# Packed loads, one pool of eight PSUM banks, four z and gate homes, and a new order and engine split in a Flamingo block

### What is the reference?

```python
# x, ctx: (16, 256, 512) f32; 32 heads of 8 channels, so 4 heads on each core
def attention(k, v, q, ssm_kernel, D):          # k = v = ctx, q = layernorm(x)
    kv = einsum('bhil,bhjl->bijhl', k, v)       # all 8x8 products of a head
    y = causal_convolution(kv, ssm_kernel)      # along l, by fft, length 512
    out = y + kv * D
    return einsum('bijhl,bhil->bjhl', out, q)

def ffn(x, gate_up, down):                      # fp4 weights, a scale per 128 inputs
    gate, up = split(x @ dequant(gate_up).T)    # 512 -> 2 * 1408
    y = (silu(gate) * up) @ dequant(down).T     # 1408 -> 512
    return y / sqrt(mean(y * y) + 1e-6)

x = x + tanh(g_xattn) * attention(ctx, ctx, layernorm(x), ssm_kernel, D)
x = x + tanh(g_ffn) * ffn(layernorm(x), gate_up, down)
```

### What was edited?

- Loads: x, columns and taps of a head come in one transfer (`rest`), for head 0 in two (`first`, `front`), in host-made layouts; the identity and the mirror are made on GpSimd. TensorE runs 26 matmuls on ones at the start.
- PSUM is one pool of eight banks with a bank number for every use; `z` and `silu_g` get four homes, `pair32` gets four (one per head), `q_rows` and `xn_rows` two.
- `z` is laid out with unit stride. No sum is left on TensorE: 7 blocks are summed on GpSimd, 9 on VectorE by one `tensor_reduce` each.
- Row statistics are all on VectorE, `make_q` all on ScalarE, the skip is added to the taps on GpSimd for three heads. Of the 66 gate rescales VectorE has 17 (28 before), of the down rescales ScalarE has 16 (11 before). VectorE gets 6 of the high and 6 of the low parts of h.
- At the end each head's output is turned and squared in two halves, with heads in the order 1, 0, 3, 2.
- The whole order of the work (`PLACES`) is new.

```diff
-PAIR_HOMES = 2
-PE_SUMS = {(0, 2), (0, 3), (1, 3), (2, 0), (3, 3)}
-POOL_SUMS = {(0, 0), (0, 1), (1, 0), (1, 1), (1, 2), (2, 1), (2, 2), (2, 3), (3, 0), (3, 1), (3, 2)}
-DVE_PAIRS = {(0, 1), (1, 1), (2, 0)}
-ACT_STATS = {1, 2, 3}
-ACT_NORMS = {1}
+PAIR_HOMES = 4
+Z_HOMES = 4
+GATE_HOMES = 4
+ONES_RUNS = 26
+DVE_PAIRS = {(0, 0), (0, 1)}
+DVE_HALFPAIRS = {(0, 0), (0, 1)}
+DVE_SKIPS = {(0,)}
+ACT_Q = {(0,), (1,), (2,), (3,)}
+ACT_NORMS = {(0,), (1,)}
+POOL_SUMS = {(1, 0), (1, 1), (2, 0), (2, 1), (2, 3), (3, 0), (3, 1)}
...
-    "conv": [[[9], [16, 21], [25, 27, 31], [34, 39, 41, 44]], ...
+    "conv": [[[14], [19, 25], [26, 36, 38], [56, 57, 58, 59]], ...
...
+CONV_BANKS = [2, 4, 2, 0, 2, 4, 0, 4, 0, 2, 4, 2, 0, 4, 2, 4]
+PAIR_BANKS = [6, 7, 0, 1, 2, 3, 7, 4, 5, 0, 6, 1, 3, 2, 7, 6, 0, 1, 3, 6, 0, 1]
...
-        z = sb("z", [P, 2, 2, SLOTS_Z * HALF, 2], F32)
+        z = sb("z", [P, Z_HOMES, 2, TERMS, HALF], F32)
-        silu_g = sb("silu_g", [P, 2, COLS], F32)
+        silu_g = sb("silu_g", [P, GATE_HOMES, COLS], F32)
...
-            load_columns(0)
-            load_rows(0)
-            load_taps(0)
-            sp.dma_start(mirrored[:, :], mirror).then_inc(mirror_in, 16)
-            sp.dma_start(skip[:, :], skips).then_inc(skips_in, 16)
-            sp.dma_start(ident[:, :], identity).then_inc(ident_in, 16)
...
+            sp.dma_start(loaded[:, 0, C_WIDE + L:WIDE], first).then_inc(first_in, 16)
+            sp.dma_start(loaded[:, 0, 0:C_WIDE + L], front).then_inc(front_in, 16)
+            for head in range(1, HEADS):
+                sp.dma_start(loaded[:, head, 0:C_WIDE + 2 * L], rest[:, head - 1, :]).then_inc(rest_in[head], 16)
...
+            def warm():
+
+                pe.wait_ge(ones_made, 1)
+                for _ in range(ONES_RUNS):
+                    pe.matmul(banks[:, ONES_BANK, 0:P], ones[:, :], ones[:, :], start=True, stop=True)
...
             def turn_block(head, n):
...
-                if (head, n) in PE_SUMS:
-                    pe.wait_ge(z_filled, (head * LB + n + 1) * 3)
-                    terms = [(s, w) for s in range(SLOTS_Z) for w in range(2) if (s, w) != (SLOTS_Z - 1, 1)]
-                    for at, (s, w) in enumerate(terms):
-                        mm = pe.matmul(block, z[:, n % 2, w, s * HALF:s * HALF + HALF, :].rearrange("p c g -> p (c g)"),
-                                       ident[:, :],
-                                       start=(at == 0), stop=(at == len(terms) - 1), is_transpose=True)
...
+                await_sum(pe, head, n)
+                pe.transpose(attended(head)[:, n * P:n * P + P], o_cols[:, head % 2, n, :],
+                             ident[:, :]).then_inc(block_turned, 1)
...
             def sum_terms(head, n):                                  # VectorE
...
-                dve.tensor_reduce(o_cols[:, head % 2, n, :].rearrange("p (c g) -> p g c", g=2),
-                                  z[:, n % 2].rearrange("p w (s c) g -> p g c s w", s=SLOTS_Z), AX_XY,
-                                  ALU.add).then_inc(o_ready, 1)
+                dve.tensor_reduce(o_cols[:, head % 2, n, :].rearrange("p (g c) -> p g c", g=2),
+                                  z[:, m % Z_HOMES].rearrange("p g s c -> p g c s"), AX_X, ALU.add).then_inc(o_ready, 1)
```

More of the change, by code:

```diff
@@ L142 @@
[L142 to L169, removed]
+def turns(stage, kept=lambda what: True):
+    return {what: n + 1 for n, what in enumerate([what for _, _, s, what in PLAN if s == stage and kept(what)])}
@@ new lines @@
+SKIPPED = [turns("add_skip", lambda what: (what in DVE_SKIPS) == dve) for dve in (False, True)]
+QUERIED = [turns("make_q", lambda what: (what in ACT_Q) == act) for act in (False, True)]
+NORMED = [turns("normalise", lambda what: (what in ACT_NORMS) == act) for act in (False, True)]
+SUMMED = turns("sum", lambda what: what not in POOL_SUMS)
+POOLED = {}
+for what in turns("sum", lambda what: what in POOL_SUMS):
+    POOLED[what] = (max(POOLED.values()) if POOLED else 0) + (5 if what in POOL_HALVED else 4)
@@ new lines @@
+HIGHS = [turns("h_high", lambda what: what in on) for on in (ACT_HIGH, POOL_HIGH, DVE_HIGH)]
+LOWS = [turns("h_low", lambda what: (what in DVE_LOW) == dve) for dve in (False, True)]
+DOWNS = turns("down")
+DOWN_SCALED = [turns("scale_down", lambda what: (what in ACT_DOWN) == act) for act in (False, True)]
+TAKEN = [turns("take_y", lambda what: (what in ACT_TAKES) == act) for act in (False, True)]
+TURNED_Y = turns("turn_y")
+SQUARED_Y = turns("square_y")
+FIRST_Y = turns("y_first")
+Y_SCALED = turns("y_scalars")
@@ new lines @@
+FINISHED = turns("finish")
+SKIP_TILES = turns("skip_tile")
+BANK_USES = {"conv": lambda head, n, b: ("conv", head * LB + n, CONV_BANKS, 2) if b == 0 else None,
+             "gate_up": lambda p, u, k: ("pair", p * IC + u, PAIR_BANKS, 1) if k == 0 else None,
+             "turn_q": lambda head: ("q", head, Q_BANKS, 1),
+             "turn_x": lambda head: ("x", head, X_BANKS, 1),
+             "turn_block": lambda head, n: ("attention", head, ATTENTION_BANKS, 1) if n == 0 else None,
+             "down": lambda p, j, c: ("y", 2 * p + j, Y_BANKS, 1) if c == 0 else None,
+             "turn_y": lambda head, j: ("turned", head, TURNED_BANKS, 2) if j == 0 else None,
+             "peaks_turn": lambda: ("peaks", 0, [PEAKS_BANK], 1)}
@@ new lines @@
+LEFT_BY, holder = {}, {}
+for _, _, stage, what in PLAN:
+    use = BANK_USES[stage](*what) if stage in BANK_USES else None
+    if use:
+        kind, at, homes, wide = use
+        used = range(homes[at], homes[at] + wide)
+        LEFT_BY[kind, at] = sorted({holder[bank] for bank in used if bank in holder})
+        holder.update({bank: (kind, at) for bank in used})
+ROW_STATS = {(stage, what[0]): n + 1 for n, (stage, what) in enumerate(
+    [(stage, what) for _, _, stage, what in PLAN if stage in ("stats", "square2")])}
@@ L173 @@
 STEP_OPS = 8
+ZEROED = 5
+X_SCALE = 2.0 ** 8
 def gate_words(batch):
@@ L185, in wait, with flamingo_block @@
         eng.wait_ge(sem, count)
-def flamingo_block(nc, x, ctx, gates, taps, skips, mirror, gu_packed, all_scales, dn_packed, identity, out):
+def flamingo_block(nc, first, front, rest, gu_packed, all_scales, dn_packed, out):
     with ExitStack() as es:
@@ L295, in flamingo_block, with conv_home, y_bank @@
-        stored = sem("stored")
-        z_zeroed = sem("z_zeroed")
-        zeroed, w_small, tanh_done = sem("zeroed"), sem("w_small"), sem("tanh_done")
-        bits_done, w_placed = sem("bits_done"), sem("w_placed")
+        banks = ps("banks", [P, 8, 512])
+        def conv_home(head, n):
+            at = CONV_BANKS[head * LB + n]
+            return banks[:, at:at + 2, :]
+        def pair_bank(i):
+            return banks[:, PAIR_BANKS[i], :]
+        def y_bank(p, j):
+            return banks[:, Y_BANKS[2 * p + j], :]
@@ new lines, in turned_y, with q_bank, attended, x_bank @@
+        def turned_y(head):
+            return banks[:, TURNED_BANKS[head]:TURNED_BANKS[head] + 2, 0:COLS]
+        def q_bank(head):
+            return banks[:, Q_BANKS[head], :]
+        def attended(head):
+            return banks[:, ATTENTION_BANKS[head], :]
+        def x_bank(head):
+            return banks[:, X_BANKS[head], :]
+        peaks_wide_row, peaks_wide_col = banks[0:32, PEAKS_BANK, 0:P], banks[:, PEAKS_BANK, P:P + 32]
+        first_in, front_in, scales_in, dn_loaded = sem("first_in"), sem("front_in"), sem("scales_in"), sem("dn_loaded")
@@ L330, in spread, with await_high, await_low, await_sum @@
             return bass.AP(tensor=ap.tensor, offset=ap.offset, ap=[a[0], a[1], [step, count], a[2]])
+        def await_high(eng, p, u):
+            by = [(p, u) in on for on in (ACT_HIGH, POOL_HIGH, DVE_HIGH)].index(True)
+            eng.wait_ge(h_hi[by], HIGHS[by][p, u])
+        def await_low(eng, p, u):
+            by = (p, u) in DVE_LOW
+            eng.wait_ge(h_lo[by], LOWS[by][p, u])
+        def await_sum(eng, head, n):
+            if (head, n) in POOL_SUMS:
+                eng.wait_ge(pool_added, POOLED[head, n])
+            else:
+                eng.wait_ge(o_ready, SUMMED[head, n])
+        def await_x(eng, head):
+            if head == 0:
+                eng.wait_ge(first_in, 16)
+            else:
+                eng.wait_ge(rest_in[head], 16)
+        def await_columns(eng, head):
+            if head == 0:
+                eng.wait_ge(front_in, 16)
+            else:
+                eng.wait_ge(rest_in[head], 16)
         block = es.enter_context(nc.Block())
@@ L375, in _ @@
             sp.dma_start(packed_dn[:, :], dn_packed).then_inc(dn_loaded, 16)
-            for head in range(HEADS):
+            for head, in FINISHED:
                 store(head)
@@ new lines, in make_q @@
+            def make_q(head):
+                at = QUERIED[1][head,]
+                act.wait_ge(mean_done, ROW_STATS["stats", head])
+                act.activation(small(head, NEG), small(head, MEAN), ACT.Copy, scale=-1.0).then_inc(q_affine, 1)
```

(112 more changed lines are left out.)

722 lines of the change are left out of this document (358 added, 364 removed), and 14 rows, old and new, of the table PLACES.

### What does the profiler show before the change?

One profiled execution on the slowest core, in us unless ns is written; L12 is line 12 of the kernel. 1 busy time (PEld: TensorE's weight loads), 2 busy tenths in 40 slices (PEclk: granted clock), 3 DMA queues, 4 the chain that ended last, 5 costly groups with the idle time before them and its releaser, 6 DMA issues. The chain is left out here.

```text
span 140.7 us, 2406 instructions; the slowest of 8 cores (136.4 to 140.7 us)
## 1 busy us (share of the span) xinstructions
PE 116.8 (83%) x794; PEld 94.2 (67%) x794; DVE 115.1 (82%) x222; ACT 74.3 (53%) x186; POOL 84.0 (60%) x121
## 2 busy tenths in 40 slices
PE   0049799499997999899779999999999999999520
PEld 0037576378765687677559978877888888887310
DVE  0686859986899999999797798989879896898922
ACT  4255365710252331116238968897795779898230
POOL 6666499619999598898896155046334340456550
PEclk9999999959999999999999999999999999999995
DMA  4789999600000000000000000000000000000033
GB/s 105 176 195 225 281 267 216 235 6 2 5 0 2 0 0 2 0 5 0 0 0 0 5 0 2 0 5 0 0 0 0 5 2 0 5 0 0 37 112 149
DMA packets 3467, 7.19 MB, mean 51 GB/s; under 512 B 768, under 2 KB 1024, under 8 KB 3328
## 3 DMA queue, kind: packets, MB, share of 16 engines
q1 hardware_dynamic: 3456, 7.05, 19.0%
HBM read 6.00 MB, written 1.05 MB: 50 GB/s over the span
## 5 line engine op out<-in xcount | busy, mean ns | idle before, releaser
L451 PE MATMUL conv_b<-pair,t_in 128*128 128x288 f32 x96 | 28.1, 434 | 0.6 <-DVE z L900 0.6
L451 PE MATMUL conv_a<-pair,t_in 128*128 128x288 f32 x64 | 19.4, 443 | 10.2 <-DVE t_in L829 9.1
L483 PE MATMUL gate_up<-xn_cols,w_gu 128*128 128x256 f16 x192 | 27.7, 273 | 0.0
L749 POOL TENSOR_TENSOR pool_sums<-z 128x512 f32<-128x512 f32 x11 | 17.4, 1580 | 8.5 <-DVE z L900 8.0
L483 PE MATMUL conv_b<-xn_cols,w_gu 128*128 128x256 f16 x160 | 22.2, 272 | 0.3
L451 PEld LDWEIGHTS conv_b<-pair,t_in 128*128 128x128 f32 x96 | 18.6, 206 | 5.4 <-DVE z L900 0.8
L603 ACT ACTIVATE gate_up<-gate_up,step_scale 128x256 f32<-128x256 f32 x42 | 16.9, 450 | 9.8 <-PE gate_up L483 9.7
L451 PEld LDWEIGHTS conv_a<-pair,t_in 128*128 128x128 f32 x64 | 12.2, 201 | 14.5 <-DMA ident<-identity 9.0
L776 POOL CAST h<-silu_g 128x256 f16<-128x256 f32 x20 | 8.2, 409 | 22.1 <-DVE silu_g L952 22.0
L483 PEld LDWEIGHTS gate_up<-xn_cols,w_gu 128*128 128x128 fp8e5 x192 | 18.8, 98 | 2.9
L784 POOL TENSOR_TENSOR h<-silu_g,h 128x256 f16<-128x256 f32 x22 | 15.3, 693 | 9.1 <-ACT h L610 7.6
(11 more groups left out here) (128 smaller groups left out, 215.1 us busy)
## 6 DMA issues: line engine op xcount, KB each, us to landing
c_cols<-ctx SPq DMA_DIRECT2D x4, 384.0 KB, 7.9
packed_gu<-gu_packed SPq DMA_DIRECT2D x1, 1152.0 KB, 11.4
x_in<-x SPq DMA_DIRECT2D x4, 256.0 KB, 8.8
t_in<-taps SPq DMA_DIRECT2D x4, 256.0 KB, 10.0
out<-x_in SPq DMA_DIRECT2D x4, 256.0 KB, 2.6
packed_dn<-dn_packed SPq DMA_DIRECT2D x1, 704.0 KB, 13.7
packed_gu<-gu_packed SPq DMA_DIRECT2D x1, 256.0 KB, 10.1
mirrored<-mirror SPq DMA_DIRECT2D x1, 64.0 KB, 5.7
```

Of the source, the lines that this page charges most:

```text
L451: mm = pe.matmul(conv_home(n)[:, half, 0:PAIRS], t_in[:, head, (n - b) * P:(n - b + 1) * P], pair32[:, head % PAIR_HOMES, 2 * b + half, :] ...
L483: mm = pe.matmul(bank[:, up * COLS:up * COLS + COLS], w, xn_cols[:, part, k, rows], start=(k == 0 and up == 0 and part == 0), stop=(up == ...
L749: pool.tensor_tensor(pool_sums[:, :, :, :], terms[:, :, 0:pairs_of, :, 0], terms[:, :, 0:pairs_of, :, 1], ALU.add).then_inc(pool_added, 1)
```

### How fast was the old version?

| | before |
|---|---|
| time, median of 3 executions | 142.87 us (142.86 to 143.32) |
| span of the profiled execution, slowest core (core 1) | 140.7 us |
| spans of the eight cores | 136.4 to 140.7 us |
| TensorE busy | 116.8 us, 83% |
| VectorE busy | 115.1 us, 82% |
| GpSimd busy | 84.0 us, 60% |
| ScalarE busy | 74.3 us, 53% |

### What was predicted before the run?

TensorE and VectorE were taken to bind together, with the chain of waits nearly all TensorE after about 75 us. 142.9 - 3.5 - 4.4 - 1 - 1 + 3 = 136 us, range 131 to 142 us.

### Faster or slower?

The edit saved 5.8% of the run time.

The kernel after takes 133.99 us (133.68 to 134.20 over four executions) beside 142.87 us: 0.942 of before, 95% interval 0.935 to 0.950, that is 8.9 us less. Some executions are disturbed, most by a lower granted clock on a few cores; all comparisons of times here are of undisturbed ones.

A forecast was written before the change was run, and what follows sets the result against it.

The forecast's parts named there:

- The earlier start: Kernel start: packed and earlier loads, warmed TensorE and new order move the first weighing from 14.69 to about 11 us, saving 3.5 us.
- The saved sums: TensorE: five sums costing 5.9 us become five single transposes of 0.3 us, 4.4 us less work for the later stretch.
- VectorE's new work: VectorE: nine added reductions, about 1.4 us each, 12 us in all; rescales of 11 us leave, mostly from the feed-forward part.
- the charge: Attention stage: 3 us added for its ending later than its earlier start allows.
- The tail: Last 9 us, holding only 1.48 us of TensorE work: squaring in halves should save about 1 us.
- The small gaps: TensorE's small gaps: more homes and banks should shorten them, put at 1 us.

### Why was the prediction right in the time and wrong in two steps?

The prediction was 136 us, in a range of 131 to 142 us, with 0.8 on faster; measured were 133.99 us. The direction and the size held, the reasons only in part. Of the five terms of its sum, one held for another cause, one named the wrong engine, one rested on a price that was too low, and the two small ones partly came out; that the total came within 2 us of the result is in good part luck.

**The earlier start (3.5 us) held in its number, but it isn't where the transfers gain.** It was forecast that packed loads, the matmuls on ones and the new order would move the first weighing of a block by the queries from 14.69 to about 11 us; it started at 11.35. But with the transfers cut and ordered as before, the new kernel still starts it at 11.37 us, and without the matmuls on ones at 10.5 to 11.5 us over the cores. So neither is needed for it when taken away singly. What is left is the new order and division of the work, in which the first weighing no longer stands behind the taps of head 1. What the transfers do is another thing: with the old ones the new kernel took 137.68 us, so 3.7 us of the gain are theirs. There is then a wait of 3.5 us at 19 us, for head 3 behind the weights, and all later weighings shift by 3.6 us. In the old order of work the packed transfers gave 2.0 us.

**The saved sums (4.4 us) were the step that failed.** The prediction said that five sums less on TensorE are "4.4 us less work on the engine that sets the later stretch". The work did go: the accumulating transposes took 5.9 us, and TensorE's busy time without the matmuls on ones fell from 116.8 to 108.3 us. But 36 of the 45 transposes ran before the last weighing, in attention, where VectorE is as full as TensorE, and not in the later stretch. In the new kernel TensorE had room there, 17.6 of 20 us busy from 20 to 40 us, while VectorE was busy for 19.9. With five sums put back on TensorE and taken off VectorE, the new kernel took 132.84 us, 1.2 us less than the change, and TensorE was then busy for 20 of these 20 us. With TensorE's sums moved to VectorE in the old kernel, nothing else changed, it took 153.43 us, 10 us more; part of that came with a fall of the granted clock to 0.69, 0.50 and 0.53 in three windows from 28 to 40 us. So the exchange was a loss that other parts paid for. In the same way the matmuls on ones shorten the first 24 convolution matmuls by 2.4 us and the total by nothing: without them the kernel took 133.7 to 134.2 us.

**VectorE's new work was mis-sized.** From the elementwise rows one reduction over 1152 elements was put at 1.4 us, 12 us in all; it took 2.13 us, 19.1 us in all. VectorE also lost time that the prediction had not counted: the 128x128 product went from 1794 to 285 ns, and the twelve unpacking steps of the gate weights (nibbles and marking, six each) and the six value steps from 14.3 to 11.1 us. VectorE's total stayed nearly the same, 115.1 and 116.5 us. The prediction charged 3 us for attention ending later than its earlier start allows. From the first to the last weighing it is 57.0 us on every core after, beside 56.4 us on core 1 of before and 53.2 us on core 0: 0.6 us longer by the slowest core, 3.8 us by a good one. So the charge holds only beside the good cores.

**The tail (1 us) gave nothing.** From the end of the last matmul to the end of the span it is 6.3 us before (134.4 to 140.7) and 6.5 us after (125.7 to 132.2). **The small gaps (1 us) came out in size.** TensorE's idle time between its first and last matmul of real work is 8.6 us before and 7.6 us after; that more homes and banks did this no run shows.

**The main cause.** 3.7 of the 8.9 us come from the transfers, by the run with the old ones. The other 5.2 us come with the new order and division of the work: with the old transfers the new kernel still took only 137.68 us, beside 142.87 us for the kernel before (142.58 us in the executions beside that run). What they do can be read in the traces. When the last block had been weighed, TensorE had 76 gate and up matmuls behind it in place of 32, which is 4.8 us of work; the order sets this number, and it is 76 too with the old transfers and with the five sums back on TensorE. From the start of the last weighing to the end of the span it is then 63.9, 63.7 and 63.7 us in these three kernels, while it is 69.6 us before, 69.5 us with packed transfers in the old order, and 71.1 us with no sums on TensorE in the old order. So the part behind attention is some 6 us shorter. Attention, which now holds more work, pays for it with little: its last weighing starts at 68.3 us, 2.7 us earlier than on the slowest core of before and 1.2 us later than on a good one.

Some of the gain is in the slowest core only. The median span of the cores was 137.5 us before, 135.1 us in the new kernel with the old transfers and 131.7 us after, so at the median core the plan gives 2.4 us and the transfers 3.4. The remaining 2.8 us of the plan come from this, that the slowest core no longer falls as far behind. On the slowest core of before TensorE was busy for only 2.0 of 4 us from 24 to 28 us, while transfers were still coming in, and its granted clock was then 0.58 from 28 to 32 us; on core 0 it was busy for 4.0 of 4 us and the clock stayed at 1.00.

The old kernel was not helped by relieving one engine. With 5.4 us of products moved from VectorE to GpSimd it took 140.6 us beside 141.1 and 142.6 (one execution, without an interval); with packed transfers and four sums moved from GpSimd to TensorE it took 141.7 us, beside 141.2 us with the packed transfers alone, and TensorE was then busy 30 of 30 us from 30 to 60. Three engines were near full together: TensorE 13.9, VectorE 14.9 and GpSimd 13.2 of 15 us from 45 to 60 us with packed transfers. The change lowers the load: GpSimd 84.0 to 64.7 us, TensorE 116.8 to 108.3, VectorE nearly unchanged, and ScalarE, which had room, 74.3 to 82.0. That this lower load is what lets the order bring 44 more matmuls into attention is argued from the traces and was not shown by a run of its own: the new order, the banks, the homes and the split of engines depend on each other and weren't taken apart. Four homes of z alone gave a ratio of 0.980 to 1.001.

### What carries over to other kernels?

When two or three engines are each near full in a stretch (here 88 to 99% busy), work moved from one to another is worth less than its length and can cost more; look at the busy time of all of them in that stretch, and first for time that none of them has to spend, such as an engine held up by another or a wait for a load that stands behind weights. After a change that frees an engine, ask again where each piece of work should run: here five sums were better done on TensorE, where it had stood idle for 2.4 of 20 us, than on VectorE. A term such as "less work on the engine that sets the time" needs the stretch in which that work runs, and the engine that is full in that stretch. When all cores run the same program and the slowest counts, look at the median core too: part of a gain can be that late transfers hurt less. An order of work and an order of transfers belong together: the first read of a head in the order says by when its transfer must be there.

### What did the runs show of the hardware?

Some of VectorE's operations on SBUF stand still while a GpSimd operation runs; the multiplications here that read PSUM don't. Three rows of before, from the timelines of VectorE and GpSimd:

```profile
4.88 0.96 DVE L963 TENSOR_TENSOR pair<-c_cols 128x768 f32<-128x768 f32 x1 [3.75 <-DMA c_cols<-ctx]
5.75 1.89 DVE L966 TENSOR_TENSOR pair<-c_cols 128x128 f32<-128x128 f32 x1
```

```profile
4.92 2.58 POOL L733 TENSOR_TENSOR pair<-c_cols 128x768 f32<-128x768 f32 x1 [1.95 <-DMA c_cols<-ctx]
```

The product of 128 elements that began at 5.75 us ended at 7.64, just behind the GpSimd operation (7.50 us). After, with GpSimd idle beside it, the same product took 0.29 us. The first line began 0.04 us ahead of GpSimd's and took 0.96 us, and it is 0.96 us without GpSimd too. The GpSimd operation, which came second there, took 2.58 us, beside 1.84 us at 10.49 us in the kernel after, where VectorE was idle for its first 0.86 us and then read PSUM. The 128x512 multiplications that read PSUM took 684 ns before and 680 after, and none of the 32 over 695 ns, though GpSimd was busy for most of that time. The Trainium skill, SBUF — State Buffer, section "SBUF: two separate sides", says that the port pair shared by VectorE and GpSimd is an exclusive lock, which whichever starts first holds for the whole instruction, for a VectorE operation with two SBUF inputs against a GpSimd operation that reads SBUF. The trace agrees, the late starter ending 0.14 us behind the holder.

A reduction isn't priced by elementwise rows: 2135 ns for 1152 elements is 1.85 ns an element, where the multiplications of 128 and 512 elements differ by 1.05 ns an element. It is nearly the same in the two layouts measured: 2342 ns for 1280 elements of the old one is 1.83 ns. The Trainium skill, VectorE: DVE Perf Modes, section "Rules for kernel authors", says to expect 1x, VectorE's base rate, of `tensor_reduce` and calls it the slowest VectorE operation; the trace agrees as far as the reduction costs more per element than the multiplications.

TensorE's granted clock fell where the engine had been partly idle, and it came back. In the old kernel with no sums on TensorE, core 5, the engine was busy for 1.40 of 4 us from 24 to 28 us; then the clock was 0.69, 0.50 (the lower of its two levels) and 0.53 in the next three windows of 4 us, and 1.00 again from 40 to 44 us. Four convolution matmuls took 1.14 us at 23.93 us and 2.12 us at 29.87 us. A short time of little work doesn't always do it: in the new kernel with the old transfers TensorE was busy for 1.44 of 4 us from 20 to 24 us on core 4, and the clock was 0.60 in the next window; on core 1 it was busy for 1.24 us, and the clock stayed at 1.00.

TensorE's first matmuls took about twice their later time, although the granted clock reads 1.00 in the windows of both (5 to 9 and 8 to 12 us): after an idle start, without the matmuls on ones, four turns at 7.13 us took 1.09 us, and behind them, at 9.64 us in the kernel after, 0.60 us.
